# Later reloads of norm buffers, other slots for on-the-fly weight units, and earlier-released first waits of TensorE, in a scan layer with a gated MLP on 8 cores

### What is the reference?

```python
dt = softplus(u @ Wdt.T + bdt) + DT_MIN
b_t = u @ Wb.T + bb
c_t = u @ Wc.T + bc
def step(x, s):                       # over the 4096 positions
    x = exp(dt_s * A) * x + dt_s * (b_s * B_base) * u_s
    y = sum(c_s * C_base * x, axis=-1) + D * u_s
x1 = layernorm(u + y)
Wg, Wu, Wd = ((wq - 128) * scale for the int32 weights gate_w, up_w, down_w)
h = silu(x1 @ Wg.T) * (x1 @ Wu.T)
out = layernorm(x1 + h @ Wd.T)
```

### What does the change do?

Three things are altered. The reload of a norm buffer is issued three blocks behind the store that frees it, instead of directly behind it, in both norms; the number of buffers stays at seven. The on-the-fly units move to slots 0 to 87: 55 there instead of 49, none in slots 88 to 95 instead of 5 (88, 89, 91, 93, 95), and 41 instead of 42 early ones. At the start of passes 1 to 3 TensorE waits for the residual that read the one PSUM bank that it writes next (`s_r2` at `t*EC - 3`, `- 2`, `- 1`, `t*EC`), instead of for the last residual of the pass before, and for nothing ahead of its second unit.

```diff
-FLY = [u for u in range(NU) if u * 9 % 16 < 9]
+FLY = [u for u in range(NU) if u < 88 and u * 5 % 8 < 5]
 EARLY = [u for u in range(NU) if u not in FLY]
...
 NS = 7
+LAG = 3
...
                         if t > 0 and LN2_AT <= s < LN2_AT + 8:
                             for hc in (2 * (s - LN2_AT), 2 * (s - LN2_AT) + 1):
                                 store_x2(t - 1, hc)
-                                if hc + NS < EC:
-                                    load_r2(t - 1, hc + NS)
+                                if hc >= LAG and hc - LAG + NS < EC:
+                                    load_r2(t - 1, hc - LAG + NS)
...
                         if t < NT - 1 and X1_AT <= s < X1_AT + 6:
                             for ec in x1_of(s):
                                 store_x1(t + 1, ec)
-                                if ec + NS < EC:
-                                    load_r(t + 1, ec + NS)
+                                if ec >= LAG and ec - LAG + NS < EC:
+                                    load_r(t + 1, ec - LAG + NS)
...
                             if s >= 2:
                                 te.wait_ge(s_m, t * IC + s - 1)
                             elif t > 0:
-                                te.wait_ge(s_r2, t * EC)
+                                te.wait_ge(s_r2, t * EC - 3 + 2 * s)
...
                             if s >= 2:
                                 te.wait_ge(s_h, t * IC + s - 1)
+                            elif t > 0:
+                                te.wait_ge(s_r2, t * EC - 2 + 2 * s)
```

### What does the profiler show before the change?

The page is one execution under the profiler, slowest core; times in us unless marked ns, Lnnn a source line. Parts: engine busy times, 40 slices in busy tenths (PEclk is TensorE's granted clock), DMA queues, the critical chain, the costliest instruction groups (busy, mean ns, idle before and its releaser), DMA issues.

```text
span 3965.3 us, 50553 instructions; the slowest of 8 cores (3902.7 to 3965.3 us)
## 1 busy us (share of the span) xinstructions
PE 3490.1 (88%) x15589; PEld 1574.2 (40%) x15904; DVE 2965.2 (75%) x3872; ACT 1616.0 (41%) x1939; POOL 261.3 (7%) x487
## 2 busy tenths in 40 slices
PE   4899898884998998848999999689999979999996
PEld 2444444442443343323444444234444434444442
DVE  2788888888999998758999998889999833222113
ACT  2667766775665655522333333323333211010000
POOL 1000000000000000121000001110000121000000
PEclk8989999997999999979999999899999989999998
DMA  9798987888999999876545466565455666444442
GB/s 166 180 207 185 208 199 176 196 216 249 245 242 238 237 248 253 253 216 213 183 175 178 167 229 242 191 205 188 165 189 194 223 210 214 149 158 150 161 176 88
DMA packets 164652, 789.21 MB, mean 199 GB/s; under 512 B 19616, under 2 KB 27808, under 8 KB 97568
## 3 DMA queue, kind: packets, MB, share of 16 engines
q1 hardware_dynamic: 70704, 390.60, 29.1%
q0 software_dynamic: 56816, 227.57, 28.3%
q10 hardware_dynamic: 36864, 167.79, 11.5%
HBM read 719.82 MB, written 201.33 MB: 232 GB/s over the span
## 4 chain that ended last, share of the span: by engine, by line
PE 25%; issue 24%; DVE 23%; DMA 20%; ACT 5%; DVEq 1%; POOL 1%; ACTq 1%; another core or an unknown queue 0%; POOLq 0%; SPq 0%
DVE xp_t L999 12%; PE psF L649 10%; PE psF L627 5%; PE psF L633 5%; DMA r2f<-x2r 4%; DVE ya_t L1021 4%; PE psF L574 3%; ACT ab_t L746 2%; DMA dbc<-stg 2%; DMA dbc<-nrm 2%; DMA x1f<-nrm 1%; DMA out<-nrm 1%; DMA out<-ab_t 1%; DMA u_bf<-u 1%; DMA out<-xp_t 1%
## 5 line engine op out<-in xcount | busy, mean ns | idle before, releaser
L627 PE MATMUL psF<-x1n,ring 128*128 128x512 bf16 x4013 | 940.4, 385 | 140.2 <-DVE x2r L1142 64.6
L999 DVE TENSOR_TENSOR_SCAN xp_t<-ab_t,cpk_t,dtbc 128x512 f32<-128x512 f32 x768 | 981.0, 1278 | 23.8 <-ACT ab_t L746 23.0
L633 PE MATMUL psF<-x1n,ring 128*128 128x512 bf16 x4015 | 929.8, 382 | 59.9 <-DVE h_t L1132 55.5
L649 PE MATMUL psF<-h_t,ring 128*128 128x512 bf16 x4014 | 898.0, 384 | 82.3 <-ACT ring L725 69.8
L746 ACT ACTIVATE ab_t<-dtbc,cpk_t 128x512 f32<-128x512 f32 x768 | 544.3, 719 | 999.5 <-DVE xp_t L999 987.9
L1021 DVE SCALAR_TENSOR_TENSOR ya_t<-xp_t,cpk_t,ya_t 128x512 f32<-128x512 f32 x960 | 697.7, 727 | 0.4
L627 PEld LDWEIGHTS psF<-x1n,ring 128*128 128x128 bf16 x4096 | 403.5, 99 | 644.4 <-issue 182.6
L649 PEld LDWEIGHTS psF<-h_t,ring 128*128 128x128 bf16 x4096 | 403.6, 99 | 577.8 <-issue 107.8
L633 PEld LDWEIGHTS psF<-x1n,ring 128*128 128x128 bf16 x4096 | 398.5, 98 | 559.6 <-issue 101.8
L574 PE MATMUL psF<-u_bf,wst 128*128 128x512 bf16 (+1 forms) x2346 | 520.9, 381 | 100.1 <-DVE dt L955 35.1
L999 DVE TENSOR_TENSOR_SCAN xp_t<-ab_t,w 128x768 f32<-128x768 f32 x256 | 448.3, 1752 | 142.3 <-ACT ab_t L746 138.7
(11 more groups left out here) (138 smaller groups left out, 1402.9 us busy)
## 6 DMA issues: line engine op xcount, KB each, us to landing
ring<-wc SPq DMA_DIRECT2D x330, 1024.0 KB, 5.8
ring<-wq POOLq DMA_DIRECT2D x96, 1024.0 KB, 16.0
wc<-ring ACTq DMA_DIRECT2D x96, 1024.0 KB, 13.0
dtbc<-dbc ACTq DMA_DIRECT2D x48, 768.0 KB, 7.0
wst<-wmix POOLq DMA_DIRECT2D x48, 512.0 KB, 12.0
dbc<-stg SPq DMA_DIRECT2D x84, 256.0 KB, 19.8
rsp<-r_t ACTq DMA_DIRECT2D x64, 256.0 KB, 4.7
x2r<-x1f POOLq DMA_DIRECT2D x64, 256.0 KB, 5.0
```

The source lines that it names most:

```text
L627: mm = te.matmul(bG[:], gate_w(NP + q, 0, k), x1n3[:, k, :], start=(k == 0), stop=(k == EC - 1))
L633: mm = te.matmul(bU[:], gate_w(NP + q, 1, k), x1n3[:, k, :], start=(k == 0), stop=(k == EC - 1))
L649: mm = te.matmul(psF[hc % 4][:], down_w(NP + q, k), h3[:, kk, :], start=(kk == 0), stop=(kk == IC - 1))
L999: ve.tensor_tensor_scan(out=x[:, i % 4, :], data0=a[:, i % 4, :], data1=w_ap, initial=0.0 if t == 0 else carry[:, en:en + 1], op0=ALU.mult ...
```

### How long did it take before?

| | before |
|---|---|
| median of 3 runs | 3956.7 us (3936.86 to 3959.42) |
| profiled execution: its time, span of the slowest core | 3966.91 us, 3965.3 us |
| TensorE matmul busy | 3490.1 us (88%) |
| VectorE busy | 2965.2 us (75%) |
| ScalarE busy | 1616.0 us (41%) |
| DMA moved | 789.21 MB, mean 199 GB/s |
| chain that ended last, by engine | PE 25%, issue 24%, DVE 23%, DMA 20%, ACT 5% |

### Did it help?

Faster: a run takes 3.0% less time than it did.

The changed kernel is faster: 0.9701 of the time before, interval 0.9644 to 0.9758, which is about 118 us of 3949.4 us. (The plain median, 3848.14 us, contains executions with a lower clock on one die, which the comparison leaves out.) The profiled execution took 3819.12 us, its slowest core spans 3817.6 us. The eight cores span 3807 us in the mean, before 3934.

A forecast was written before the change was run, and what follows sets the result against it. Pass 0 was taken as bound by VectorE and DMA together, with TensorE idle at pass ends behind the norm. Gains of 113 us less a 30 us charge gave net 83 us: 3874 us, 8 in 10 between 3815 and 3935.

The forecast's parts named there:

- two waits of TensorE: After pass 0, 69.8 us for units subtracted by ScalarE; at later pass starts, 64.6 us for VectorE's last residual.
- the 45 predicted: End of pass 0, 1640 to 1770 us: of 58 us VectorE idle, 45 us gained.
- The ends of passes 1 and 2: Pass 1's end: 34 us VectorE idle, 30 gained; the next end, bound by TensorE, returns its 23 us of idle.
- a norm of 16 blocks: Norm at a pass end: nine reloads at some 6 us a block, about 55 us, falling to about 25.
- What the sum needed: At pass ends, a norm of about 25 us, below the 55 us the last eight units take at full speed.
- The second norms: The second norms, reloaded in the same manner as the first, give 15 us more.
- a charge of 30 us: Slots 0 to 87: six more on-the-fly units, some 12 MB or 52 us of DMA against 44 free; 30 us charged.
- the strongest way to a slower kernel: DMA-held pass 0: six units delay decays and weights, 40 us back, 90 lost, 4005 us; chance of slower 0.05.
- The bank by bank waits: TensorE's waits at the starts of passes 1 to 3: worth only a few us once the norm is fast.
- The main mechanism: Norm reloads wait in GpSimd's queue for their stores, 5.55 us in the row, then VectorE waits 4.00 us for the load.

### Why was the prediction right, and which terms were off?

**The main cause is the lag.** The prediction said that each reload of a norm buffer stood in GpSimd's queue until the store just issued from it had landed, about 5 us each, and that VectorE, and behind it TensorE, waited for that loop. With the reload three blocks behind its store (the lag) and nothing else changed, the kernel took 0.9753 of the time before, of the 0.9701 of the whole change. From slot 86 of pass 0, the statistics ahead of the first norm, to the end, where the reloads work, the lag took away 93.0 us put on the kernel before (2334.2 to 2241.2 us, mean of the cores) and 92.6 us put on the kernel with the new list of on-the-fly units (2306.5 to 2213.9). Some 60 of them lie at the first norms, at the ends of passes 0, 1 and 2 (19.5, 19.3 and 20.8), and 33 at the second norms. GpSimd's stalls at these reloads fell from 254 to 10 us per core.

The Trainium skill, page "DMA: Bandwidth & Descriptors", section "Anatomy of one DMA — SWDGE (gpsimd) path", says that DMA engines don't wait on semaphores: the wait stands on the issuing sequencer, ahead of the dispatch. The trace agrees: in the kernel before GpSimd stood 5.55 us behind one such store, ahead of a load that had only to be issued. By that section the fixed cost of a transfer, some 2 us, is mostly the receipt of its last bytes; no run here parts those 5.55 us.

**The late on-the-fly units hold the end of pass 0 too.** The prediction put the norm behind two waits of TensorE: after pass 0 for weight units from which ScalarE has to subtract 128, and at the starts of the later passes for the last residual (VectorE's sum of the MLP's output and its input). For the first that holds only in part. From slot 86 to pass 1 TensorE waited 61.8 us for subtracted units before (mean of the cores), and with the lag alone still 38.9 us. The fall fits the queue that norm and units share: the load of the last late unit was issued 120 us after the statistics before, behind all nine reloads of the norm, and 86 us after them with the lag. With the new list alone, which has no such unit in slots 88 to 95, this wait was 0.2 us, but TensorE waited 44.6 us at the start of pass 1 for VectorE behind the norm, and pass 0 as a whole became 9 us longer. The stretch shrank by 19.5 us with the lag alone, 30.7 with the list alone and 63.4 with the whole change. Of these, 15.3 are an earlier start that is lost again behind it; the remaining 48 stand against the 45 predicted.

**The ends of passes 1 and 2.** Predicted 30 and 23 us back from the idle of VectorE and TensorE; from slot 86 to the next pass the change took 32.8 and 22.0 us. With the lag alone it was 19.3 and 20.8. The other 13 us at the end of pass 1 are the earlier start that the bank by bank waits give (TensorE waits for one residual at a time), and are lost again behind it. So the 30 us were met in part by luck: the norm was worth 19 there.

**The norm did not fall to 25 us.** The prediction put a norm of 16 blocks at 55 us before and 25 after. On the slowest core of each trace, from the first subtraction to the last product, the one after pass 0 took 81 us before and 47 after, the one after pass 1 68 and 50. The loads pace it only in part now; VectorE has residuals and scan steps of the same slots between the blocks. What the sum needed held all the same: after the statistics of pass 1 TensorE works through its last ten units without a break (320 matmuls in 69.23 us), and the norm now fits into that stretch but for the 4 to 14 us, depending on the core, that TensorE waits for the last block to be cast to bf16 by ScalarE at the starts of passes 1 and 2; at the start of pass 3 it waits for nothing.

**The second norms were undersized.** Predicted 15 us for all three, without a row to size them by. Measured with the lag alone: the stretches behind the three pass starts fell by 11.1, 11.4 and 11.0 us, 33 in all. In the first sixteen slots of passes 1 to 3 VectorE waited 10.6, 11.4 and 22.0 us for reloaded blocks before and at most 0.1 with the lag, and TensorE's waits for VectorE's gating steps there fell from 11.1, 10.3 and 6.3 us to 2.3, 1.8 and none (mean of the cores).

**The list does not pay in pass 0.** The prediction counted a gain at the end of pass 0, 45 us together with the lag, and a charge of 30 us for six more units in slots 0 to 87. The charge was right in size: up to slot 86 pass 0 took 30 us longer in the changed kernel (677.1 to 707.1 us), and between 23 and 39 us in the three pairs of runs that differ by the list. The traces show it on ScalarE: in these slots ScalarE waited 132 us for casting loads to land instead of 90, and VectorE 59 us for ScalarE's decays and gates instead of 23 (mean of the cores). This is the delay that the prediction named as the strongest way to a slower kernel, at the price of the charge and not at three times it; the waits for residual stores that it named there stayed as well (178 and 190 us per core) and did not keep the ends of the passes from shrinking. What the list gives back from slot 86 of pass 0 to the end is 27 to 30 us in each pair. So behind the first stage it is worth nearly nothing, between 11.5 us of loss and 7 of gain.

**The step that was missing: the first stage.** The prediction left it unchanged. It took 890 us instead of 923 in the changed kernel, a quarter of the whole gain. Most of it is the list, which sends 41 instead of 42 units through that stage: three kernels with 42 had 923, 918 and 925 us, four with 41 had 904, 903, 900 and 890. With one more on-the-fly unit and no other change the kernel took 0.9953 of the time before. So the list earns its 20 us or so there, 23 in the means. The rest, about 10 us, is the scatter between executions with the same first stage. What VectorE waits for in that stage, before and after (us in total, times, longest; core 4):

```profile
DVE xp_t L999 <- ACT ab_t L746: 138.7, 45, 18.1
```

```profile
DVE xp_t L1002 <- ACT ab_t L749: 97.2, 36, 16.7
```

ScalarE's decays come late there. In the mean of the cores this wait was 115 us before, 92 with one early unit less and 80 with four less; it fell by 23 and 35 us, and the stage by 23 and 36. ScalarE in turn waits until blocks of the projections that are put aside in memory for later passes have landed (81.5 and 64.2 us on its two kinds of staging buffers before, 68.0 and 63.2 after, core 4). That one casting load, one subtraction of 3.7 us and one store of 1 MB less shorten the stage by 23 us, while three more save only 12, is measured; that they do it by crowding those stores is argued, not shown.

**The bank by bank waits.** Predicted a few us once the norm is fast; from slot 86 of pass 0 to the end they are worth 4 us with the new list (2213.9 to 2210.0 us) and 1 us with the old one (2241.2 to 2240.1). They move the start of passes 1 and 2 forward by 7 to 15 us, and the gate part behind (the 64 units of gate and up) grows by nearly as much, because VectorE paces it: TensorE, started early, waits 10.6 and 9.8 us for VectorE's gating steps in the first sixteen slots of passes 1 and 2, where it waits 2.1 and 1.5 us without the early start.

In sum: predicted 113 us of gains less 30, 83; measured 127 in the mean of the cores and 118 by the ratio. By the ratio that is 3831 us, inside the range of 3815 to 3935 us, 43 us below the forecast. The main mechanism and the size of its charge were right. The first stage, 33 us there, was left out, the second norms were sized at half, 15 for 33, and the lag's gain at the end of pass 1 was sized 11 us too high, 30 for 19.

### What carries over to other kernels?

In a queue that issues in order, a wait for a transfer to land holds up everything behind it (here 254 us of GpSimd per core, the late units' loads among what stood behind); issue a few independent transfers in between, and the same buffers do. Ask of an earlier start whether the end moves too: measure from a mark ahead of the change to the end of the program, since a start that runs ahead of the engine that paces it is given back. When work moves from one stage to another to free a spot, price it in both stages.

### What did the runs show of the hardware?

After a wait TensorE resumed at a lower granted clock. The start of pass 3 before (core 4) and in the changed kernel (core 7):

```profile
3244.54 6.26 PE L627 MATMUL psF<-x1n,ring 128*128 128x512 bf16 x16 [22.33 <-DVE x2r L1142]
3250.63 3.62 PE L633 MATMUL psF<-x1n,ring 128*128 128x512 bf16 x16
```

```profile
3108.74 3.62 PE L628 MATMUL psF<-x1n,ring 128*128 128x512 bf16 x16
```

The first 16 matmuls took 6.26 us after 22.33 us of waiting before, and 3.62 us in the changed kernel, where nothing was waited for. In the 69 us of matmuls ahead of the wait the granted clock was 1.00, the higher of its two levels (2.4 GHz); in the 6.06 us behind it 0.56, for the most part the lower (1.2 GHz); in the changed kernel it was 1.00 on both sides. The Trainium skill, page "TensorE: Matmul & The Clock Gate", section "Part 1: The HAM clock gate", says the same of direction: the throttled state is the default, activity releases it. Over the kernel the mean clock of the cores rose from 0.952 to 0.970. A removed wait so returned more than its own length, 2.6 us more in this row.

The first stage scatters. With the same list and so the same work it took 904, 903 and 890 us in the mean of the cores in three executions, and the cores of one execution differed by 27 to 37 us. A gain of that size in this stage, where the DMA share was 0.86 (kernel before, core 4), can't be read from one pair of profiles.
